# A pairwise-product kernel: batches of six, a lag of four and products moved by ScalarE in the second narrow part

### Which function is being tuned?

```python
# e: (1024, 40, 64), one looked-up row of 64 numbers for each of 40 fields
e = jnp.stack([tbl_0[ids[:, 0]], ..., tbl_39[ids[:, 39]]], axis=1)
row, col = np.triu_indices(40, k=1)              # 780 pairs of fields
z = jnp.einsum('bpk,epk,bpe->bp', e[:, row], kernel, e[:, col])
h = jnp.concatenate([z, dense_ctx], axis=1)
h = jnp.maximum(h @ W_top1 + b_top1, 0.0)
h = jnp.maximum(h @ W_top2 + b_top2, 0.0)
y = h @ W_top3
```

### Which lines change?

The batch size and the lag are now given per part instead of per width. Parts 0 and 2 keep theirs (4 and 3; 8 and 5); part 1 goes from batches of about 4 and a lag of 3 to batches of about 6 and a lag of 4. The rule by which ScalarE moves products to SBUF now also holds in part 1.

```diff
-BATCHED = {256: 4, 512: 8}
+BATCHED = [4, 6, 8]
...
-LAG = {256: 3, 512: 5}
+LAG = [3, 4, 5]
...
-def batches_of(visits, width):
+def batches_of(visits, part):
...
-        shares = max(1, round(len(mine) / BATCHED[width]))
+        shares = max(1, round(len(mine) / BATCHED[part]))
...
-    BATCHES += [[at + v for v in batch] for batch in batches_of(mine, width)]
+    BATCHES += [[at + v for v in batch] for batch in batches_of(mine, part)]
...
-SUMS_DUE = [batch[-1] + LAG[PARTS[VISITS[batch[0]][0]][1]] for batch in BATCHES]
+SUMS_DUE = [batch[-1] + LAG[VISITS[batch[0]][0]] for batch in BATCHES]
...
-    return v >= FIRST[2 * BLOCKS] and v - max((d for d in SUMS_DUE if d <= v), default=v) in (1, 2, 3, 4, 5)
+    return v >= FIRST[BLOCKS] and v - max((d for d in SUMS_DUE if d <= v), default=v) in (1, 2, 3, 4, 5)
```

### Where does the old version spend its time?

How to read it: one execution, slowest core, us unless ns; L and a number is a source line. 1 busy time by engine, 2 the same in 40 slices (tenths; PEclk the granted TensorE clock), 3 DMA queues, 4 the chain that set the end, 5 groups by cost and what they waited for, 6 DMA issues and landing times.

```text
span 665.5 us, 12346 instructions
## 1 busy us (share of the span) xinstructions
PE 630.0 (95%) x5076; PEld 331.8 (50%) x5076; DVE 453.8 (68%) x407; ACT 184.1 (28%) x277; POOL 330.0 (50%) x324
## 2 busy tenths in 40 slices
PE   0589999999999999999989999999999999999997
PEld 0256667676666677676533343334333333333443
DVE  0257777788677778786678788888888888890000
ACT  1111101101121100102246463636363535451111
POOL 6777777736576657767778888784000000000000
PEclk9989999999999999999999999999999999999999
DMA  5234444444344444443423223222121212300000
GB/s 162 47 86 106 111 123 109 126 108 105 97 106 105 123 121 107 120 113 103 105 64 80 61 61 80 63 60 73 40 60 39 61 40 60 126 2 5 4 0 0
DMA packets 29447, 52.62 MB, mean 79 GB/s; under 512 B 8713, under 2 KB 8849, under 8 KB 29265
## 3 DMA queue, kind: packets, MB, share of 16 engines
q1 hardware_dynamic: 19152, 41.34, 20.8%
q0 software_dynamic: 10240, 10.51, 9.0%
HBM read 51.55 MB, written 0.00 MB: 77 GB/s over the span
## 4 chain that ended last, share of the span: by engine, by line
PE 89%; POOL 4%; issue 3%; DVE 2%; DMA 1%; ACT 1%; DVEq 0%
PE prod L319 49%; PE zsum L344 27%; PE prod L365 5%; POOL raw L280 4%; PE turned L297 3%; DVE y L511 2%; PE prod L384 2%; PE prod L326 1%; PE turned L365 1%; PE zsum L365 1%; PE turned L384 1%; DMA idx<-ids 0%; DMA raw<-tbl,idx 0%; ACT taken L456 0%; PE prod L374 0%
## 5 line engine op out<-in xcount | busy, mean ns | idle before, releaser
L280 POOL DMA_INDIRECT raw<-tbl,idx x320 | 329.8, 1031 | 127.7 <-issue 94.2
L511 DVE TENSOR_TENSOR y<-prod,emb 128x1024 f32<-128x1024 f32 (+1 forms) x273 | 306.0, 1171 | 121.9 <-PE prod L319 121.7
L319 PE MATMUL prod<-emb,kw 64*128 64x256 f32 (+1 forms) x2280 | 357.0, 459 | 2.1 <-DVE y L511 1.7
L319 PEld LDWEIGHTS prod<-emb,kw 64*128 64x128 f32 x2280 | 214.4, 188 | 128.6 <-issue 54.7
L344 PE MATMUL zsum<-y,cst 128*32 128x256 f32 (+1 forms) x2340 | 187.9, 453 | 1.5 <-DVE y L511 1.5
L511 DVE TENSOR_TENSOR y<-taken,emb 128x1024 f32<-128x1024 f32 x119 | 137.5, 1220 | 16.5 <-ACT taken L456 16.5
L456 ACT COPY taken<-prod 128x1024 f32<-128x1024 f32 x121 | 113.5, 1030 | 57.9 <-PE prod L319 56.9
L344 PEld LDWEIGHTS zsum<-y,cst 128*32 128x32 f32 x2340 | 71.8, 109 | 107.4 <-issue 57.9
L432 ACT COPY diag<-turned 64x256 f32<-64x256 f32 (+1 forms) x60 | 26.3, 438 | 252.7 <-PE turned L297 252.3
L297 PE MATMUL turned<-cst,raw 128*128 128x128 f32 x160 | 28.2, 294 | 27.6 <-DMA raw<-tbl,idx 25.4
L447 ACT COPY z<-zsum 128x256 f32<-128x256 f32 (+1 forms) x21 | 9.3, 444 | 120.4 <-PE zsum L344 120.4
(11 more groups left out here) (22 smaller groups left out, 29.4 us busy)
## 6 DMA issues: line engine op xcount, KB each, us to landing
kw<-kstream SPq DMA_DIRECT2D x117, 320.0 KB
raw<-tbl,idx POOLq DMA_INDIRECT x320
raw<-w SPq DMA_DIRECT2D x1, 1600.0 KB, 9.0
w_sb<-w SPq DMA_DIRECT2D x1, 512.0 KB
z_rest<-z SPq DMA_DIRECT2D x32, 8.0 KB
z_rest<-dense_t SPq DMA_DIRECT2D x4, 64.0 KB
idx<-ids SPq DMA_DIRECT2D x1, 160.0 KB, 2.7
cst<-consts SPq DMA_DIRECT2D x1, 95.0 KB, 3.0
```

What stands on the lines that cost most here:

```text
L280: pool.indirect_dma_start(raw[:, slot, i, EMBED * f:EMBED * (f + 1)], None, tables[field], bass.IndirectOffsetOnAxis(ap=idx[:, t, field:fi ...
L319: last = pe.matmul(acc[:, f, to], w[rows, :], emb_of[rows, kept(h, n), cols], start=True, stop=True, tile_position=(EMBED * f, 0))
L511: dve.tensor_tensor(y[:, v % Y_RING, :, used].rearrange("p f (k c) -> p f k c", k=two), products[:, :, used].rearrange("p f (k c) -> p f k ...
```

### How long did it take before?

| | before |
|---|---|
| median of 3 runs | 667.55 us |
| the profiled execution | 667.3 us, its span 665.5 us |
| TensorE matmul busy | 630.0 us (95%) |
| VectorE busy | 453.8 us (68%) |
| ScalarE busy | 184.1 us (28%) |
| GpSimd busy (gathers) | 330.0 us (50%) |
| TensorE in 220 to 260 us | 39.94 of 40 us |
| chain that ended last | PE prod L319 49%, PE zsum L344 27% |

### What did the forecast say?

TensorE was taken as the bound in the second narrow part, where only gaps can shrink. The terms: 667.5 - 2.8 - 1.7 + 1.6 = 664.6 us, with waits for y net zero; range 662.6 to 667.0.

### Faster or slower?

The edit hardly moved the run time (-0.19%).

| | before | changed |
|---|---|---|
| median, 22 runs each, same chip | 668.05 us | 667.0 us |
| lowest to highest | 667.25 to 670.17 us | 665.83 to 667.4 us |
| ratio of the times, 95% interval | | 0.9981 (0.9974 to 0.9988) |
| profiled execution, its span | 667.3, 665.5 us | 667.08, 665.3 us |
| first turn after the last sum of part one, to first wide sum | 162.25 us | 160.57 us |

The change makes the kernel faster by 0.19%, or 0.8 to 1.7 us. The step between the medians is 1.05 us, a little over a third of the 2.9 us that were forecast. The last line of the table is the distance from the first transposes after the last sum of part one (181.31 us before, 182.77 us after) to the first sum of the wide part (343.56 and 343.34 us). It holds all that the change touches.

What follows compares the result with a forecast made beforehand.

Steps and rivals of the forecast that it cites:

- Seven switches between products and sums fewer, 2.8 us: Second narrow part: 26 batches become 19, each batch less saving about 0.4 us, worth 2.8 us in all.
- The start of the wide part, 1.7 us: Start of the wide part: TensorE's wait of 1.68 us for VectorE should go, 1.7 us gained.
- Two turns in a row, 1.6 us lost: Second part: turns of blocks 6 and 7 join those of 4 and 5, waiting for ScalarE's copies, about 1.6 us lost.
- "Net zero, give or take 1 us": Second part: sums' waits for the third visit's y lose 0.1 to 0.2 us a batch, about as much as before.
- The strongest way to end slower: Twelve six-visit windows each lose 0.5 us on y, the wait at the wide start stays: 668.9 us; slower 0.07.

### Why was the prediction wrong?

The forecast was 664.6 us, 2.9 us below 667.5. The kernel takes 667.0 us against 668.05, a step of 1.05 us. The profiled runs are compared by the part that the change touches, from the first transposes after part one's last sum to the first sum of the wide part: 162.25 us before, 160.57 us after, 1.68 us less. The direction was right, the size was not.

The main cause of the measured outcome: fewer switches and an earlier start of the wide part gain 4.7 us, and the same change gives 3.0 us of it back, 1.65 us in a group of transposes (a "turn") that waits behind another and 1.3 us in longer waits of TensorE's products and sums. With the two turns kept apart, and all else of the change in, the part took 159.03 us instead of 160.57; with a lag of five visits instead of four it took 158.22. Most of the gain is the lag's: with the lag of four as the only change it took 158.66 us. The larger batch did not pay at that lag. With nothing moved by ScalarE and the lag of four in both, batches of six took 162.07 us and batches of four 158.66 us, 3.4 us less; ScalarE's copies win back 1.5 us of that. Step by step:

- **Seven switches between products and sums fewer, 2.8 us: held.** The changed kernel has 19 batches in the second part instead of 26. With a lag of five, six visits take 5.38 us to their sum, and four took 3.66 us before, which leaves 0.22 us for each stretch of products. From start to start, sums of 48 and of 32 matmuls take 2.72 us (208.56 to 211.28) and about 1.86 us, which leaves 0.14. At 0.36 to 0.39 us a batch, seven are 2.5 to 2.7 us. This price is read from starts; the runs that differ in the batch size alone differ also in turns and waits. The Trainium skill, "TensorEngine Tiling (Array Packing)", section Key Properties, says that changing the tiling mode drains TensorE. The products (64-row tiles) and the sums (32-column tiles) differ in it, and the rest of 0.14 and 0.22 us at the changes is in line with that, though no run separates a drain from another cause.
- **The start of the wide part, 1.7 us: held, a little low.** It gives 1.96 us, and a kernel with nothing but the lag of four has the same gain.
- **Two turns in a row, 1.6 us lost: held.** The wait is 1.65 us in the trace, and keeping the turns apart gives 1.54 us back.
- **"Net zero, give or take 1 us" for the waits inside the stretches of products: this step failed.** A stretch is the run of products between two sums; its excess is the time beyond what the same products take undisturbed. In the second part it grew from 3.3 to 4.6 us, 1.3 us lost. The forecast set the full stretches of six right (0.14 us each, against 0.1 to 0.2), but held that "today's batches lose about as much". They do not: full stretches of four lost nothing, so the full stretches account for 0.5 us of the loss. The other 0.8 us is in stretches with a one-step visit of half the length: 13 of them lost 0.25 us on average before, 11 lose 0.36 us now, eight of them 0.3 to 0.6 us. Part of the excess is a wait that the forecast did not have. With batches of six and a lag of five, no sum's wait for a late `y` is named any more, yet 2.2 us stay; with batches of four and a lag of four it is 1.7 us. Where such a stretch was looked at, a product waited for one of three PSUM buffers. An estimate from these two: the sums' waits for `y` grew from 1.6 to 2.4 us, the rest from 1.7 to 2.2.

The terms as measured, -2.7 - 1.96 + 1.65 + 1.3, give -1.7 us, and the trace has -1.68. The switches are counted here at 0.39 us, as the excess is counted against 0.25 us for a stretch.

The rest of the gap is in the baseline. The forecast counted from 667.5 us. Of 22 times of the kernel before, 11 lie at 667.25 to 667.71 and 11 at 668.38 to 670.17 (medians 667.55 and 668.80). Of the changed kernel's, 21 lie at 666.75 to 667.4 and one at 665.83. From the upper group of the one to the large group of the other, the step is 1.8 us, and from the lower group to the single time 1.7 us, both near the trace. The profiled runs show two starts of the kernel, 1.46 us apart, ahead of anything that the change touches; the next section but one shows them. That the groups of times are these two starts is inferred, since only one run of each kernel has a trace. If so, the medians show 1.05 us because the changed kernel fell nearly always into the later start. Why it did so is open: what differs in the program comes after that point. The kernel with the turns kept apart and the one with the lag alone started late in their profiled runs too, while the ones with the lag of five and with nothing moved started early.

The strongest way to end slower, given as 668.9 us, did not come about: it needed 0.5 us lost in each window of six visits and an unchanged start of the wide part. The windows of six are eleven, not the twelve it counted, and they lost 0.24 us on average.

### What carries over to other kernels?

A batch size, a lag and a rule for moving work that are changed together should be priced one by one: here the lag alone took the time to 664.83 us, while the three together reached 667.0 us, and batches of six in place of four at that lag cost 3.4 us. Where producer and consumer are within 0.1 us of each other in the average window, price the windows with short items singly; here those carried 4.0 of the 4.6 us of waits. And where one schedule is hung onto another (turns placed at due sums), list what falls onto the same place after the change.

### What did the hardware show that was not expected?

During start-up TensorE's granted clock drops once, and where the drop falls goes with a start that is 1.46 us later or not. TensorE's timeline of the kernel before, in the profiled run:

```profile
35.15 0.41 PE L297 MATMUL turned<-cst,raw 128*128 128x128 f32 x2 [2.05 <-DMA raw<-tbl,idx]
35.49 4.55 PE L319 MATMUL prod<-emb,kw 64*128 64x256 f32 x24
40.07 0.41 PE L297 MATMUL turned<-cst,raw 128*128 128x128 f32 x2
```

The windows view gives busy time of each engine, then the granted clock, the DMA share and GB/s. The same run:

```profile
36.00:38.00 2.00, 2.00 (x12) 1.60 (x12) 0.70 (x1) 0.36 (x1) 1.40 (x2) 0.50 0.13 22
38.00:40.00 2.00, 2.00 (x14) 1.37 (x10) 1.52 (x2) 0.00 (x0) 1.43 (x2) 0.69 0.19 29
...
42.00:43.00 1.00, 1.00 (x22) 0.42 (x14) 0.82 (x1) 0.00 (x0) 0.69 (x2) 1.00 0.57 84
```

The changed kernel, the same two views:

```profile
35.43 2.86 PE L319 MATMUL prod<-emb,kw 64*128 64x256 f32 x24
40.74 0.41 PE L297 MATMUL turned<-cst,raw 128*128 128x128 f32 x2 [2.45 <-DMA raw<-tbl,idx]
...
42.61 2.66 PE L344 MATMUL zsum<-y,cst 128*32 128x256 f32 x24
```

```profile
36.00:38.00 2.00, 2.00 (x22) 1.71 (x18) 1.39 (x2) 0.30 (x1) 1.43 (x2) 1.00 0.13 25
38.00:40.00 2.00, 0.29 (x4) 0.00 (x0) 2.00 (x2) 0.00 (x0) 1.40 (x2) 1.00 0.68 185
...
41.00:42.00 1.00, 1.00 (x8) 0.84 (x8) 0.00 (x0) 0.63 (x2) 0.75 (x1) 0.81 0.21 33
42.00:43.00 1.00, 1.00 (x8) 0.20 (x8) 0.28 (x1) 0.00 (x0) 0.69 (x2) 0.50 0.15 33
43.00:44.00 1.00, 1.00 (x16) 0.50 (x12) 0.95 (x1) 0.00 (x0) 0.69 (x2) 0.50 0.41 88
44.00:45.00 1.00, 1.00 (x16) 0.29 (x8) 0.00 (x0) 0.00 (x0) 0.69 (x2) 0.50 0.80 288
```

Both kernels run the same instructions here. Both spend some 3 us at 1.2 GHz (0.50) instead of 2.4. In the first case the clock falls after TensorE had idled 2.05 us for a gathered block; its products then take 4.55 us instead of 2.86. The next block is ready when they end, at 40.07 us; with the lag of five, where the same drop occurs, TensorE still waited 0.15 us for it. So the slow products fill time in which TensorE would have waited. In the second case the products run at full clock, TensorE idles 2.45 us for the block at 40.74 us, and the clock falls then. The sum of 24 matmuls takes 2.66 us instead of 1.50, and all that follows is 1.46 us later.

Not all of that is the clock. From the first products after this block to the end of that sum, TensorE needs 1.6 us more (41.08 to 45.21 us, against 40.41 to 42.91). The block itself comes 0.7 us later, and a wait of 0.80 us for the block after it is gone. The later block goes with more traffic ahead of it, 185 GB/s in 38 to 40 us against 29: a load of kernel weights, which a finished product releases, runs from 37.47 us instead of 39.00. Whether that load delays the block was not tested.

The Trainium skill, "TensorE: Matmul & The Clock Gate", Part 1: The HAM clock gate, says of the hardware's activity monitor that "it doesn't reset when your kernel starts". Two places for the same drop are compatible with that. No run here tests it, and the two runs differ ahead of the drop too: TensorE idled 2.05 us before its products in the one and 1.31 us in the other.
